# Attention's high and low parts ahead of K's in every body from body 2 on

## The edit

In both places the condition `late`, so far true in bodies 27 to 30, becomes true in all bodies from 2 to 30. On ScalarE `a_high(n, 0)` then stands ahead of `k_high(m)`. On VectorE the order of bodies 2 to 26 was: rotation of the fourth Q, rotation of K, `add_output(n - 1, 3)`, `k_low(m)`, `a_low(n, 0)`, the low part of a weight chunk, `a_low(n, 1)`, `v_low(m)`. It is now: rotation of the fourth Q, rotation of K, `a_low(n, 0)`, `k_low(m)`, `add_output(n - 1, 3)`, the low part of a weight chunk, `a_low(n, 1)`, `v_low(m)`. Nothing is added or taken away.

```diff
@@ ScalarE, body @@
-                late = first is not None or second is not None
+                late = n > 1
                 if ln == NG - 1 or late:
                     a_high(n, 0)
                 if n > 0:
```

## What the kernel has to compute

```python
x = x + attention(layernorm(x), ctx, ctx, mask)    # softmax(30 * tanh(q.k / 30 / sqrt(128))) @ v, then @ Wo; rotary q, k
x = x + ffn(layernorm(x))                          # top-8 of 128 slots, softmax, value projection, uncertainty gate
```

## Where the time went without the edit

| | |
|---|---|
| median of 3 runs | 1058.83 us (1057.6 to 1059.01) |
| profiled execution: time, span | 1058.67 us, 1056.9 us |
| busy share of the span | TensorE 98%, VectorE 82%, GpSimd 43%, ScalarE 37% |
| granted TensorE clock, mean | 0.994 |
| chain that ended last, by engine | PE 81%, DVE 11%, ACT 2%, DMA 2%, issue 2%, POOL 2% |
| longest wait of TensorE by line, whole span | `pv_ps` L473 for DVE `attn` L1484: 3.4 us in 6 waits, the longest 1.0 us |

### Its profile

The page is one execution under the profiler, slowest core; times in us unless marked ns, Lnnn a source line. Parts: engine busy times, 40 slices in busy tenths (PEclk is TensorE's granted clock), DMA queues, the critical chain, the costliest instruction groups (busy, mean ns, idle before and its releaser), DMA issues.

```text
span 1056.9 us, 18888 instructions
## 1 busy us (share of the span) xinstructions
PE 1033.7 (98%) x7614; PEld 552.8 (52%) x7614; DVE 868.5 (82%) x1296; ACT 388.0 (37%) x693; POOL 458.8 (43%) x392
## 2 busy tenths in 40 slices
PE   8999999999999999999999999999999999999996
PEld 6565554555555545555555455555544555555553
DVE  6999887787888977878878778788887898898777
ACT  4564422333333223333332233334323234333445
POOL 4675444333443443334444433344434335334453
PEclk9999999999999999999999999999999999999997
DMA  9111201111111111111110111111212000000004
GB/s 371 60 29 59 66 26 46 46 45 37 36 47 42 50 46 47 46 36 37 45 45 22 47 46 47 36 41 41 71 28 87 21 8 15 21 21 7 15 21 160
DMA packets 45862, 53.25 MB, mean 50 GB/s; under 512 B 3792, under 2 KB 37200, under 8 KB 45136
## 3 DMA queue, kind: packets, MB, share of 16 engines
q1 hardware_dynamic: 44624, 50.27, 14.5%
q10 hardware_dynamic: 1152, 1.78, 0.5%
HBM read 47.58 MB, written 4.46 MB: 49 GB/s over the span
## 4 chain that ended last, share of the span: by engine, by line
PE 81%; DVE 11%; ACT 2%; DMA 2%; issue 2%; POOL 2%; ACTq 0%; SPq 0%; DVEq 0%; POOLq 0%
PE proj_ps L402 40%; PE out_ps L402 27%; PE pv_ps L473 4%; PE score_ps L451 4%; DVE rot_s L1518 3%; PE score_ps L459 2%; DVE rot_c L1523 1%; DVE rot_c L1515 1%; DVE attn L1484 1%; DMA m_u<-mask_t_dram 1%; DVE xT L1510 1%; DMA rden<-rden_d 1%; PE pv_ps L402 1%; DMA w_raw<-weights_dram 0%; DVE w L1484 0%
## 5 line engine op out<-in xcount | busy, mean ns | idle before, releaser
L402 PE MATMUL proj_ps<-xT,w 128*128 128x512 f16 x1524 | 350.6, 380 | 2.0 <-DVE rden L1518 1.1
L402 PE MATMUL out_ps<-w,attn 128*128 128x512 f16 x1536 | 351.8, 379 | 0.0
L402 PEld LDWEIGHTS out_ps<-w,attn 128*128 128x128 f16 x1536 | 149.9, 98 | 179.7 <-issue 1.6
L402 PEld LDWEIGHTS proj_ps<-xT,w 128*128 128x128 f16 x1524 | 141.8, 98 | 177.8 <-issue 18.2
L1309 POOL TENSOR_TENSOR qT<-rot_c,qT 128x512 f16<-128x512 f32 x128 | 149.8, 1170 | 145.1 <-ACT qT L942 145.1
L1515 DVE TENSOR_TENSOR rot_c<-proj_ps,cos_q 128x512 f32<-128x512 f32 x128 | 87.7, 686 | 121.3 <-PE proj_ps L402 121.1
L1518 DVE TENSOR_TENSOR rot_s<-proj_ps,sin_q 64x512 f32<-64x512 f32 x256 | 176.1, 688 | 3.4
L1355 POOL TENSOR_TENSOR e<-e,mask 128x512 f32<-128x512 f32 x64 | 81.2, 1291 | 212.6 <-ACT e L1067 212.6
L958 ACT CAST prob<-e 128x512 f16<-128x512 f32 x64 | 39.5, 618 | 334.4 <-POOL e L1360 334.4
L1360 POOL TENSOR_TENSOR e<-e,rden 128x512 f32<-128x512 f32 x64 | 81.1, 1268 | 178.0 <-DMA rden<-rden_d 178.0
L1523 DVE TENSOR_TENSOR rot_c<-rot_c,rot_s 128x512 f32<-128x512 f32 x155 | 142.4, 919 | 5.3
(11 more groups left out here) (271 smaller groups left out, 867.2 us busy)
## 6 DMA issues: line engine op xcount, KB each, us to landing
w_raw<-weights_dram SPq DMA_DIRECT2D x28, 640.0 KB, 3.9
rden<-rden_d SPq DMA_DIRECT2D x128, 128.0 KB, 2.9
out_dram<-x_res SPq DMA_DIRECT2D x14, 256.0 KB, 2.0
x_res<-x_dram SPq DMA_DIRECT2D x3, 1024.0 KB, 17.6
w<-weights_dram SPq DMA_DIRECT2D x2, 640.0 KB, 11.8
cT<-ctx_t_dram SPq DMA_DIRECT2D x4, 256.0 KB, 5.2
x_res<-x_dram ACTq DMA_DIRECT2D x4, 256.0 KB, 5.4
cT<-ctx_t_dram SPq DMA_DIRECT2D x1, 1024.0 KB, 13.2
```

Source lines behind the costliest of these rows:

```text
L402: last = nc.tensor.matmul(out_ap, a, b, start=i == 0, stop=i == len(terms) - 1)
```

## Measured

The edit hardly moved the run time (-0.34%).

The changed kernel takes 1055.28 us (median of six runs, 1054.99 to 1055.74) against 1058.92 us for the kernel before (median of six, 1057.60 to 1059.67): a ratio of 0.9966, 95% interval 0.9956 to 0.9976. That is 3.64 us less, and the spread between executions shrank from 2.1 to 0.75 us.

The account below looks back on a forecast made before the run. TensorE was taken to bound the kernel, with no work added or removed; 1058.83 - 2.3 us of its waits at the values product of half 1 gave about 1056.6 us, range 1055.4 to 1058.7.

Parts of the forecast that it names:

- only its waits at the values product of half 1 can be won: TensorE has no other gaps in an ordinary body; this product waits until VectorE has read half 0 out of PSUM.
- These waits are 2.4 us: From 100 to 860 us, TensorE lost 2.4 us in 4 waits at the values product of half 1.
- an ordinary body has nothing to win: Attention's low part ends at 398.98 us and the values product starts at 399.26 us without a wait.
- the gain is 2.3 us: Nearly all of the 2.4 us at the values product should go, as the longest wait was 1.0 us.
- The lower end of the range, 1055.4 us: Fastest time in the predicted range for the whole changed kernel; faster by over 0.2% had chance 0.48.
- VectorE comes late in bodies with two weight chunks: Such bodies were the example of where VectorE comes late and attention's low part gains by skipping 1.37 us.
- Attention's low part skips 1.37 us of VectorE's work: Where VectorE comes late, the low part skips the output addition and K's low part, 0.68 + 0.69 us.
- bounded by its high part: Attention's low part still follows its high part, 1.08 us for two instructions, which now skips K's high part.
- K's low part stays ahead of the scores: In an ordinary body K's low part, moved back, would end near 399.7 us, before the scores at 400.01.
- they would wait 0.1 us in each body: Slower case: a semaphore's delay costs the scores 0.1 us in 25 bodies, about 1060.1 us; slower by over 0.2%: 0.09.
- Nothing needs the addition and the weight split soon: The fourth output addition and the weight split end up to 0.7 us later, which was taken to delay nothing.

## Review

### Why the prediction was right in direction and too small

The main cause, as measured: in the old order attention's low part followed the end of K's rotation, by ScalarE's queue and by VectorE's, and that end moves from body to body, in bodies 3 to 23 along with the time at which a DMA brings GpSimd the inverse sums. In the recorded execution K's rotation ended 26.37 to 26.60 us into the bodies that were in time (the longer body 25 aside), and 26.69 us or later in those in which TensorE waited. Eight of the 25 bodies lost 3.24 us together; in the new order the low part follows the values product alone, and all eight take 30.08 us. Neither queue alone gains anything: with VectorE's order alone the kernel took 1059.98 us against 1059.77, with ScalarE's alone 1079.54 us. One more addition of 0.69 us on VectorE in each of these bodies cost 7.7 us in the old order and about 1.3 us in the new.

- *TensorE bounds the kernel and no work is added or removed, so only its waits at the values product of half 1 can be won.* Right: bodies that waited for nothing took 30.08 us before and after.
- *These waits are 2.4 us, and an ordinary body has nothing to win; so the gain is 2.3 us.* This is the step that failed, by the size of its term. The list of waits gave 2.4 us in four bodies. The lengths of the bodies gave 3.24 us: the four listed ones exceeded 30.08 us by 2.63 us, and four more (3, 4, 6 and 21) by 0.10 to 0.22 us each, 0.61 us together, which the list does not show. So ordinary bodies did have something to win. Besides, the list tells of one execution, while the loss differs from one to the next: the kernel before ranged from 1057.60 to 1059.67 us, the changed one from 1054.99 to 1055.74 us. The median of before lies 0.25 us above its recorded execution and that of after 0.46 us below its own, so 2.93 us between the recorded ones (body 25 and the ends of the kernel took 0.3 us back) became 3.64 us between the medians; which executions were recorded is chance. The lower end of the range, 1055.4 us, allowed for neither, and the median came out 0.12 us under it.
- *VectorE comes late in bodies with two weight chunks.* Too narrow. Of the three such bodies 2 was late, but 10 and 23 took 30.09 and 30.08 us, and the seven other late ones split no second chunk. With the old order kept in bodies 3 to 23 the kernel took 1057.06 us, and its late bodies were others in part: 23, with two chunks, lost 0.87 us and 20, with one, 0.43 us. What the late ones among bodies 3 to 23 had in common, in both executions, was inverse sums that reached GpSimd late.
- *Attention's low part skips 1.37 us of VectorE's work (the addition and K's low part) and is bounded by its high part, which skips K's.* Right in mechanism, and the two bounds were nearly the same: with VectorE's order alone the low part started only 0.1 us earlier. It now starts 0.4 us earlier in an ordinary body, so the order also gave the margin that a later DMA uses up. The output addition's 0.68 us was not part of the gain: with it ahead again the kernel took 1055.45 us, a ratio of 0.9965 against 0.9966.
- *K's low part stays ahead of the scores, and otherwise they would wait 0.1 us in each body.* It ends 0.92 us ahead of them in an ordinary body, where about 0.3 us was forecast, since the low part in front of it moved forward too. No such wait is in the trace.
- *Nothing needs the addition and the weight split soon.* Right for the addition, wrong for the split: the Q projection of the next body needs it soon in part of the bodies. After the change the split is done 0.36 us ahead of it in body 8; with VectorE's order alone it came too late and cost 0.02 to 0.36 us in each of bodies 3 to 10, 23 and 24, so the forecast held with little room.

### What to carry to other kernels

When one engine never rests, compare the lengths of bodies that should be alike: their excess over the shortest is what its waits cost, small ones included, which a list of waits can leave out. On an in-order queue put first what the busiest engine needs next, and do so on every engine of that chain, as one queue alone gained nothing here. An operation that just meets its need in one trace can be a cost in another execution (body 23 lost nothing in one and 0.87 us in another, with the same order in that body); ask what moves it before calling the place empty.

### What the runs showed of the hardware

ScalarE and VectorE let a later instruction wait behind one whose input is missing: in body 8 of the kernel before, attention's high part on ScalarE stood behind K's, which started 0.49 us after the values product had ended; with ScalarE's order alone VectorE idled 1.18 us before K's low part while attention's high part, which its next instruction needs, was finished 0.5 us before that low part began. The Trainium skill, PSUM — Partial Sum Buffer, "Engine vs sequencer instructions", calls these queues strict FIFO; the trace agrees.

The same sum of 128x512 on VectorE took 0.69 us alone and 0.86 and 1.50 us in bodies 7 and 8 of the kernel before while GpSimd's instruction ran, ending 0.55 us after it in both.
